# Splitting the halo copies of a depthwise convolution between two issuing engines, regrouping the channel sums, and writing out two loops

## The chip, the cores and the metric

One core of one Trainium2 chip. The metric is the device time of one execution of the program in microseconds (us). Engines are named as in the profile: PE is TensorE (PEld its weight loads), DVE is VectorE, ACT is ScalarE, POOL is GpSimd, SP is SyncE, which here only issues DMAs.

## What is computed

x has the shape (4, 64, 256, 64): batch, channels, rows T, columns F. In short:

```python
y = conv7x7_depthwise(ln_c(x)) + dw_b          # layer norm over channels first
y = layernorm_c(y) * ln_g + ln_b
y = (gelu(y @ w1.T + b1) @ w2.T + b2) * ls
x = x + y
t = tokens(x)                                  # (B, T*F, 64)
wx = batchnorm(layernorm(t) @ W.T)
ys = scan(lambda s, w: sigmoid(w + s @ V.T), 0, wx)   # along T*F
out = t + ys
```

## The kernel before

All 64 channels of all four batches lie in the SBUF tensor `field` (batches in two pairs, m = 0 and 1, seen as `inner[:, m, c]`, 264 columns a channel). The kernel is written engine by engine with hand-placed semaphores, so the order on each engine is the order in the source. It has four stages.

1. **First statistics.** Mean and mean square over the channels of pair 0. PE adds channels through an identity matrix into PSUM (`add_x`, L1255), ACT squares (`square_x`, L660), DVE adds the squares (`sum_x2`, L844), and `norm_x` (L906, L907) subtracts the mean and multiplies by the inverse deviation, eight channels a call.
2. **Convolution.** 32 turns of four channels, T0 to T15 for pair 0 and T16 to T31 for pair 1. For a channel, `conv` on PE does two products with the centre (L1281) and one with the halo (L1283), an fp32 product being two records, into one of four PSUM areas `conv_out`. ACT empties it twice (`keep_ring`: L674 keeps the value, L677 its square). SP loads the taps of a channel into one of four slots once the channel before in that slot is done (`conv_done`, L394). POOL copies the halo inside SBUF, four DMAs a turn (`halo_copy`, L380, two sides by two shifts) into one of three halo buffers, and adds four channels' squares per turn (L591, L595). During pair 0's turns the statistics of pair 1 are made: ACT issues a load of four channels after each of T0 to T7 (L371) and squares after T0 to T11, DVE sums x of channels 24 to 63 (`sum_x`, into the SBUF tile `x_chunk`) and all squares, while PE has already summed channels 0 to 23. Then `variance`, ACT's root (L666, placed between T12 and T13), `inverse` (L894) and `norm_x(1, j)`; T16 and T17 need `norm_x(1, 0)`. Between the normalisations DVE adds the convolution's results (`sum_conv`, into `bank_tw`) and reduces POOL's squares (L995), which POOL awaits before it adds those of T17, in its queue ahead of the halo of T21.
3. **Blocks.** 64 blocks of the two-layer network and the second norm, software-pipelined. It starts with `turn_y(0)` and T31 on PE, then `turn_y(1)` (L1324).
4. **Scan.** Ten warm-up and 32 main steps of four independent chains: PE multiplies (L1417), DVE adds (L1176), ACT applies the sigmoid (L801). POOL adds the states of 30 of the 32 steps to the tokens (L354), DVE the last two, and SP stores.

The loops of stages 2 and 4 are hardware loops (`rolled`): inside one, addresses come from a register.

## Time and profile before

| | |
|---|---|
| median of 3 runs | 739.47 us (737.29 to 740.72) |
| profiled execution | 741.58 us, span of its trace 739.8 us |
| busy share of the span | PE 92%, DVE 83%, ACT 66%, POOL 47% |
| chain that ended last | PE 72%, DVE 15%, DMA 7%, issue 3% |

A busy share is an average over stages that wait for different things, and a matmul's end is modelled, so 92% does not mean that PE is at its limit. Times in the trace are us from the start of its span; terms worked out from it are compared with the execution's own 741.58 us.

### The profile page before, as it was taken

How to read it: one execution, taken by the hardware profiler on the slowest of the kernel's cores; microseconds unless marked ns; L12 is line 12 of the kernel's file. 1: busy time of each engine (PE TensorE's matmuls, PEld its weight loads, DVE VectorE, ACT ScalarE, POOL GpSimd, SP SyncE). 2: the span in 40 equal slices, each digit the busy share in tenths (PEclk: the TensorE clock that was granted, in tenths of full speed). 3: DMA queues.
4: the chain of work that ended last, by engine and by line, in shares of the span. 5: the costliest groups of instructions: out<-in, count | busy, mean ns of one | idle time of the engine just before them, and what ended most of it. 6: DMA issues, size and time to landing. Idle time of an engine off the chain costs nothing.

```text
span 739.8 us, 11968 instructions
## 1 busy us (share of the span) xinstructions
PE 677.2 (92%) x2955; PEld 395.2 (53%) x2955; DVE 610.4 (83%) x1007; ACT 491.6 (66%) x852; POOL 345.4 (47%) x289
## 2 busy tenths in 40 slices
PE   6987889799999799999999999999999998799992
PEld 5876668577778534444444444444444433466661
DVE  5899799999983588888888888888888877888887
ACT  6445667355556587777777777777777774588872
POOL 1655668376988213233223322232223226029995
PEclk9998999899999999999999999999999999899997
DMA  9958897466777113444444444444445444739995
GB/s 372 381 129 205 230 237 191 122 176 189 203 192 196 51 43 101 120 149 135 142 132 146 139 144 131 141 146 138 135 130 155 137 139 171 300 155 347 420 396 202
DMA packets 77235, 136.19 MB, mean 184 GB/s; under 512 B 14832, under 2 KB 49200, under 8 KB 75904
## 3 DMA queue, kind: packets, MB, share of 16 engines
q1 hardware_dynamic: 69152, 121.26, 49.7%
q0 software_dynamic: 6880, 10.01, 6.2%
q10 hardware_dynamic: 1152, 4.33, 2.3%
q8 instruction: 21, 0.34, 0.2%
q14 instruction: 30, 0.25, 0.1%
HBM read 92.08 MB, written 33.80 MB: 170 GB/s over the span
## 4 chain that ended last, share of the span: by engine, by line
PE 72%; DVE 15%; DMA 7%; issue 3%; ACT 1%; POOL 1%; DVEq 0%; SPq 0%; ACTq 0%; POOLq 0%
PE bank_h L1334 16%; PE bank_oy L1366 15%; PE bank_h L1417 10%; PE bank_tw L1359 8%; PE bank_h L1281 7%; DMA arena<-in_taps 5%; DVE arena L844 4%; PE bank_oy L1255 4%; PE bank_oy L1324 4%; PE bank_tw L1316 4%; PE bank_h L1283 3%; DVE bank_tw L844 2%; DVE field L906 2%; DMA arena<-field 1%; DVE arena L354 1%
## 5 line engine op out<-in xcount | busy, mean ns | idle before, releaser
L611 POOL TENSOR_TENSOR arena<-t_var,half 128x8 f32<-128x8 f32 x64 | 105.7, 1652 | 260.5 <-DVE t_var L1040 260.5
L1281 PE MATMUL bank_h<-field,arena 128*128 (+1 forms) x512 | 139.8, 396 | 23.6 <-DMA arena<-in_taps 13.3
L746 ACT ACTIVATE arena<-bank_h,b_all 128x1024 f32<-128x1024 f32 x128 | 136.5, 1131 | 0.0
L1334 PE MATMUL bank_h<-y_t,w_c 64*128 64x512 f32 x512 | 127.5, 616 | 0.6 <-ACT arena L746 0.6
L1366 PE MATMUL bank_oy<-arena,w_s 128*64 128x512 f32 x512 | 124.0, 605 | 0.6 <-DVE arena L1104 0.6
L1281 PEld LDWEIGHTS bank_h<-field,arena 128*128 128x128 f32 x512 | 97.8, 196 | 48.6 <-issue 31.9
L674 ACT ACTIVATE field<-bank_h,dwb 128x256 f32<-128x256 f32 (+1 forms) x128 | 60.8, 475 | 75.8 <-PE bank_h L1283 75.5
L380 POOL DMA_DIRECT2D arena<-field x128 | 78.9, 622 | 49.8 <-PE bank_h L1283 27.9
L1176 DVE SCALAR_TENSOR_TENSOR bank_h<-field,bn,bank_h 128x256 f32<-128x256 f32 (+1 forms) x188 | 75.9, 459 | 13.2 <-PE bank_h L1417 12.2
L354 POOL TENSOR_TENSOR arena<-arena,field 128x1024 f32<-128x1024 f32 x30 | 69.5, 2383 | 25.4 <-ACT field L801 25.4
L1283 PE MATMUL bank_h<-arena 96*128 96x256 f32 x256 | 78.3, 387 | 0.0
L1104 DVE SCALAR_TENSOR_TENSOR arena<-bank_oy,cols,arena 128x512 f32<-128x512 f32 x64 | 48.0, 751 | 35.3 <-PE bank_oy L1366 34.9
L765 ACT ACTIVATE bank_tw<-bank_tw 128x512 f32<-128x512 f32 x62 | 36.1, 582 | 61.7 <-DVE t_sum L1056 61.6
L1024 DVE TENSOR_TENSOR arena<-field 128x512 f32<-128x512 f32 x64 | 70.9, 1107 | 7.2 <-PE bank_oy L1324 7.1
L1366 PEld LDWEIGHTS bank_oy<-arena,w_s 128*64 128x64 f32 x512 | 31.1, 136 | 85.0 <-issue 85.0
L591 POOL TENSOR_TENSOR arena<-arena 128x1024 f32<-128x1024 f32 x28 | 66.6, 2378 | 13.9 <-ACT arena L677 13.5
L1359 PE MATMUL bank_tw<-arena,w_diag 128*128 128x512 f32 x118 | 66.4, 644 | 0.3 <-ACT field L778 0.3
L1334 PEld LDWEIGHTS bank_h<-y_t,w_c 64*128 64x128 f32 x512 | 44.0, 186 | 41.9 <-issue 41.9
L1417 PE MATMUL bank_h<-field,v_diag 128*128 (+1 forms) x248 | 61.6, 391 | 4.0 <-ACT field L801 1.9
L801 ACT ACTIVATE field<-bank_h,bn 128x256 f32 (+1 forms) x128 | 55.4, 474 | 12.9 <-DVE bank_h L1176 12.8
L844 DVE TENSOR_TENSOR arena<-arena 128x1056 f32<-128x1056 f32 (+2 forms) x38 | 52.2, 1373 | 13.8 <-ACT arena L660 12.9
L677 ACT ACTIVATE arena<-bank_h,dwb 128x256 f32<-128x256 f32 (+1 forms) x128 | 60.0, 469 | 0.0
(143 smaller groups left out, 978.8 us busy)
## 6 DMA issues: line engine op xcount, KB each, us to landing
arena<-in_taps SPq DMA_DIRECT2D x128, 192.0 KB, 3.1
arena<-in_x_blocks SPq DMA_DIRECT2D x64, 256.0 KB, 2.6
t_dram<-arena SPq DMA_DIRECT2D x64, 256.0 KB, 3.0
arena<-t_dram SPq DMA_DIRECT2D x32, 512.0 KB, 6.3
out<-arena SPq DMA_DIRECT2D x32, 512.0 KB, 5.2
arena<-r_dram SPq DMA_DIRECT2D x120, 128.0 KB, 2.9
arena<-field POOLq DMA_DIRECT2D x128, 73.5 KB, 3.5
field<-in_xa SPq DMA_DIRECT2D x8, 1056.0 KB, 12.0
```

The costliest lines, as they stand in the source:

```text
L354: return eng.tensor_tensor(at, at, by_strip[:, strip], ALU.add)
L380: return eng.dma_start(halo[to:to + HALO_F * R_IN, k, :, to_at:to_at + HALO_RUN], slots_of[source:source + HALO_F * R_IN, m, bass.ds(2 * i ...
L611: pool.tensor_tensor(r, t_var[:, (k - 5) % 4, :].rearrange("p (t g) -> p t g", g=2), half[:].rearrange("p (t g) -> p t g", g=2), ALU.pow). ...
L746: nc.scalar.activation(hidden[:, kk % 2, q, :], bank_h[q][:], ACT.Gelu_apprx_tanh, bias=b1_all[:, q:q + 1]).then_inc(gelu_done, 1)
L844: return dve.tensor_tensor(out, a, b, ALU.add)
L1176: last = dve.scalar_tensor_tensor(to, wx, bn[:, 6:7], to, ALU.mult, ALU.add)
L1281: pe.matmul(conv_out[j], tap_ring[:, j, shift * P:(shift + 1) * P], strips[:, m, c, :, :, shift:shift + R_OUT], start=(shift == 0), stop=F ...
L1283: pe.matmul(conv_out[j], tap_ring[0:HALO, j, 2 * P:3 * P], halo_strips[:, group, j, :, :, 0:R_OUT], start=False, stop=True).then_inc(conv_ ...
L1334: last = pe.matmul(bank_h[q][:, g * BLOCK:(g + 1) * BLOCK], w1_c[gp, q * P:(q + 1) * P], y_t[gp, kk, :], start=True, stop=True)
L1359: pe.matmul(bank_w, w_diag[:], t_norm, start=True, stop=True).then_inc(wx_done, 1)
L1366: last = pe.matmul(bank_o[g * C:(g + 1) * C, :], w2_s[:, q, :], hidden[:, kk, q, g * BLOCK:(g + 1) * BLOCK], start=(q == 0), stop=(q == 1))
L1417: pe.matmul(pre[lane], v_diag[:], y, start=True, stop=True).then_inc(vy_done[lane], 1)
```

## The change

- The four halo copies of a turn are split: POOL keeps side 0, ACT issues side 1 (`load_right_halo`), two turns ahead, at the start of `keep_ring`, with waits of its own on `normed1` and `conv_done`, and a semaphore of its own that `conv` awaits.
- The late loads of x are issued after T0, T1, T3, T4, T5, T7, T8 and T9.
- PE sums channels 0 to 31 of pair 1 instead of 0 to 23, the last eight between T1 and T2, now into `bank_tw`. DVE sums 32 to 63 in additions of two channels (528 columns) into PSUM (`x_total`).
- `sum_conv(0, 0)` moves behind the variance, and the other sums and `norm_x(1, j)` are reordered.
- The four small setup products of PE move from behind T30 to behind T27, and `centre_weights` and the first `scale_y` on DVE move with them.
- Every `rolled` loop of convolution and scan is written out.

```diff
-ON_TENSOR = (C - LOAD, 24)
+X_TURNS = (0, 1, 3, 4, 5, 7, 8, 9)
+ON_TENSOR = (C - LOAD, C // 2)
-        x_sum = [means[0], bank_h[1][:, 512:512 + BOTH]]
+        x_sum = [means[0], bank_t[:, 0:BOTH]]
+        x_total = bank_tw[:, 0:2 * BOTH].rearrange("p (c q) -> p c q", c=2)
-                with rolled(eng, 1, F_IN, MAIN_STEP) as i:
+                for i in range(1, F_IN, MAIN_STEP):
-                for side in range(2):
-                    for shift in range(2):
-                        halo_copy(pool, side, shift, m, i, k % HALO_RING).then_inc(halo_in[k % HALO_RING], 16)
+                for shift in range(2):
+                    halo_copy(pool, 0, shift, m, i, k % HALO_RING).then_inc(halo_in[k % HALO_RING], 16)
+            def load_right_halo(turn):
+                if turn < NP * C // TAP_RING:
+                    act.wait_ge(normed1, (turn + 1) * TAP_RING)
+                    if turn >= HALO_RING:
+                        act.wait_ge(conv_done, (turn - HALO_RING + 1) * TAP_RING)
+                    m, i = divmod(turn * TAP_RING, C)
+                    for shift in range(2):
+                        halo_copy(act, 1, shift, m, i, turn % HALO_RING).then_inc(halo_right_in[turn % HALO_RING], 16)
             def keep_ring(m, g, half, i):
+                load_right_halo((m * C + g * GROUP + i) // TAP_RING + 2)
...
-                        late = g * GROUP + i
-                        if late < HALF:
-                            load_x(act, 1, HALF + late, SQUARES, x_late_in[late // SQUARES])
+                        turn = (g * GROUP + i) // TAP_RING
+                        if turn in X_TURNS:
+                            late = X_TURNS.index(turn)
+                            load_x(act, 1, HALF + late * SQUARES, SQUARES, x_late_in[late])
...
                 for c in range(start, end, SQUARES):
                     second_x(dve, c)
+                    pairs = [flat(inner[:, 1, k:k + 2]) for k in (c, c + 2)]
+                    if c == ON_TENSOR[1]:
+                        dve.wait_ge(x_part_kept, 1)
+                        link(add(x_total, pairs[0], pairs[1]))
+                    else:
+                        for pair in pairs:
+                            link(add(x_total, x_total, pair))
...
-            add_x(1, LATE_LOAD, ON_TENSOR[1] - LATE_LOAD, False, True)
+            add_x(1, LATE_LOAD, GROUP, False, False)
             pe.wait_ge(halo_zeroed, 1)
             conv(0, 0, 0, True)
             conv(0, TAP_RING, 1)
-            with rolled(pe, 2 * TAP_RING, 14 * TAP_RING, CONV_TURN) as i:
+            add_x(1, LATE_LOAD + GROUP, GROUP, False, True)
+            for i in range(2 * TAP_RING, 14 * TAP_RING, CONV_TURN):
...
-            with rolled(pe, 0, 15 * TAP_RING, CONV_TURN) as i:
+            for i in range(0, 12 * TAP_RING, CONV_TURN):
...
             last.then_inc(setup_pe, 1)
+
+            for t in range(28, 31):
+                conv(1, (t - 16) * TAP_RING, t)
```

Three places in the order of the engines. First DVE at the end of pair 1's sums of x: `arena` holds `x_chunk`, the sums of squares and `x_mean`, `bank_tw` holds `x_total` in the changed kernel. Before:

```order
L844 TENSOR_TENSOR arena<-arena,field 128x1056 [waits x_late_in6,x_late_in7,x_late_in5,square_summed]
L844 TENSOR_TENSOR arena<-arena,field 128x1056 [waits chain] x2
L844 TENSOR_TENSOR arena<-arena 128x528 [waits chain]
L844 TENSOR_TENSOR arena<-arena 128x264 [waits chain]
L844 TENSOR_TENSOR arena<-arena,bn_parts 128x264 [waits x_part_kept,chain]
L861 TENSOR_SCALAR arena<-arena 128x264 [waits chain]
L844 TENSOR_TENSOR bank_tw<-field 128x1024 [waits conv_kept,chain]
```

And now:

```order
L854 TENSOR_TENSOR bank_tw<-bank_tw,field 128x528 [waits x_late_in6,square_summed]
L854 TENSOR_TENSOR bank_tw<-bank_tw,field 128x528 [waits chain]
L854 TENSOR_TENSOR bank_tw<-bank_tw,field 128x528 [waits x_late_in7,chain]
L854 TENSOR_TENSOR bank_tw<-bank_tw,field 128x528 [waits chain]
L854 TENSOR_TENSOR arena<-bank_tw,bn_parts 128x264 [waits chain]
L854 TENSOR_TENSOR arena<-arena,bank_tw 128x264 [waits chain]
L870 TENSOR_SCALAR arena<-arena 128x264 [waits chain]
```

The additions that read and wrote SBUF now have one operand and the result in PSUM, and the sum of convolution results (the last row before) has left this place.

Second PE at the end of the convolution. Before, the setup products (`same_g`, `cols`) stand between T30, the last of the loop, and `turn_y(0)` (L1324):

```order
L1283 MATMUL bank_h<-arena 128x256
L102 REGISTER_ALU
L102 COMPARE_AND_BRANCH
L1307 MATMUL bank_oy<-arena,same_g 128x256 [waits consts,weights_in,normed1]
L1308 MATMUL bank_oy<-arena,same_g 128x64
L1310 MATMUL bank_oy<-cols,arena 128x1 x2
L1324 MATMUL bank_oy<-ident,arena 128x128 [waits y_scaled_ready,consts]
L1324 MATMUL bank_oy<-ident,arena 128x128 x3
L1281 MATMUL bank_h<-field,arena 128x256 [waits taps_in0,conv_kept,halo_in1,normed1]
```

Now they stand between T27 and T28:

```order
L1291 MATMUL bank_h<-arena 128x256
L1316 MATMUL bank_oy<-arena,same_g 128x256 [waits consts,weights_in,normed1]
L1317 MATMUL bank_oy<-arena,same_g 128x64
L1319 MATMUL bank_oy<-cols,arena 128x1 x2
L1289 MATMUL bank_h<-field,arena 128x256 [waits taps_in0,halo_right_in1,conv_kept,halo_in1,normed1]
```

So the answer of DVE to them (`w_diag`, `w_c`) is no longer awaited between T30 and T31.

Third DVE in a main step of the scan. Before, in the loop, the wait stands on an instruction of its own ahead of each addition:

```order
L1176 ISA [waits vy_done0]
L1176 SCALAR_TENSOR_TENSOR bank_h<-field,bn,bank_h 128x256
L1176 ISA [waits vy_done1]
L1176 SCALAR_TENSOR_TENSOR bank_h<-field,bn,bank_h 128x256
L1176 ISA [waits vy_done2]
```

Now it stands on the addition:

```order
L1185 SCALAR_TENSOR_TENSOR bank_h<-field,bn,bank_h 128x256 [waits vy_done0]
L1185 SCALAR_TENSOR_TENSOR bank_h<-field,bn,bank_h 128x256 [waits vy_done1]
L1185 SCALAR_TENSOR_TENSOR bank_h<-field,bn,bank_h 128x256 [waits vy_done2]
L1185 SCALAR_TENSOR_TENSOR bank_h<-field,bn,bank_h 128x256 [waits vy_done3]
```

The same holds for PE's and ACT's instructions of the scan and of the convolution's loops.

## Rows read from the trace of the kernel before

**Rows 1.** The chain that ended last, 36 to 275 us: start, us, what

```profile
51.62 6.34 DMA arena<-in_taps
...
177.67 2.35 POOL arena L595
...
181.81 3.66 DMA arena<-field
```

**Rows 2.** Waits of PE, 43 to 128 us: total, times, longest

```profile
PE bank_h L1281 <- DMA arena<-in_taps: 10.6, 11, 2.3
```

**Rows 3.** Timeline of PE: start, us, operation, count, idle time before and its releaser

```profile
33.05 10.84 PE L1255 MATMUL bank_h<-field,ident 128*128 128x264 f32 x48
...
46.01 1.10 PE L1281 MATMUL bank_h<-field,arena 128*128 128x256 f32 x4 [2.11 <-DMA arena<-field]
...
131.22 1.03 PE L1281 MATMUL bank_h<-field,arena 128*128 x4
...
132.51 1.03 PE L1281 MATMUL bank_h<-field,arena 128*128 x4
...
143.09 2.04 PE L1281 MATMUL bank_h<-field,arena 128*128 128x256 f32 x4 [5.21 <-ACT arena L677]
...
157.48 1.13 PE L1281 MATMUL bank_h<-field,arena 128*128 x4 [1.85 <-DMA arena<-field]
...
185.88 1.13 PE L1281 MATMUL bank_h<-field,arena 128*128 x4 [0.80 <-DMA arena<-field]
...
240.77 0.60 PE L1307 MATMUL bank_oy<-arena,same_g 128*128 128x256 f32 x2
...
245.22 0.63 PE L1324 MATMUL bank_oy<-ident,arena 128*128 128x128 f32 x4 [3.16 <-DVE arena L1024]
...
253.66 0.66 PE L1324 MATMUL bank_oy<-ident,arena 128*128 128x128 f32 x4 [0.93 <-ACT arena L677]
```

**Rows 4.** Groups of DVE by form, 57.6 to 146.6 us: busy, mean ns

```profile
L844 DVE TENSOR_TENSOR arena<-arena,field 128x1056 f32<-128x1056 f32 x8 | 19.4, 2419 | 0.3
...
L844 DVE TENSOR_TENSOR arena<-field 128x1056 f32<-128x1056 f32 x1 | 3.3, 3345 | 0.0
...
L844 DVE TENSOR_TENSOR bank_tw<-bank_tw,field 128x1024 f32<-128x1024 f32 x2 | 2.5, 1232 | 0.1
```

**Rows 5.** Timeline of DVE

```profile
128.27 4.09 DVE L844 TENSOR_TENSOR arena<-arena 128x528 f32<-128x528 f32 x2
...
144.67 1.81 DVE L894 RECIPROCAL bank_oy<-arena 128x264 f32<-128x264 f32 x1
```

**Rows 6.** Timeline of ACT

```profile
127.35 1.08 ACT L660 ACTIVATE arena<-field 128x1056 f32<-128x1056 f32 x1
...
141.79 0.42 ACT L666 ACTIVATE arena<-arena 128x264 f32<-128x264 f32 x1 [8.24 <-DVE arena L890]
```

**Rows 7.** Timeline of POOL

```profile
151.62 2.47 POOL L380 DMA_DIRECT2D arena<-field x4 [12.17 <-DVE field L907]
...
684.29 46.33 POOL L354 TENSOR_TENSOR arena<-arena,field 128x1024 f32<-128x1024 f32 x20
```

**Rows 8.** A group of the page: busy, mean ns, idle before and releaser

```profile
L674 ACT ACTIVATE field<-bank_h,dwb 128x256 f32<-128x256 f32 (+1 forms) x128 | 60.8, 475 | 75.8 <-PE bank_h L1283 75.5
```

**Rows 9.** DMA issues: KB each, median us to landing; then one group's issue in ns

```profile
arena<-field POOLq DMA_DIRECT2D x128, 73.5 KB, 3.5
field<-in_xa ACTq DMA_DIRECT2D x8, 528.0 KB, 4.6
...
L415 SPq DMA_DIRECT2D t_dram<-arena x64: 378/592/722, 302.5 to 622.3; - x64
```

**Rows 10.** Timeline of PE's weight loads in the scan, starts of three steps

```profile
691.45 1.59 PEld L1417 LDWEIGHTS bank_h<-field,v_diag 128*128 128x128 f32 x8 [0.42 <-ACT field L801]
...
693.34 1.59 PEld L1417 LDWEIGHTS bank_h<-field,v_diag 128*128 128x128 f32 x8 [0.29 <-issue]
...
695.50 1.59 PEld L1417 LDWEIGHTS bank_h<-field,v_diag 128*128 128x128 f32 x8 [0.57 <-issue]
```

More of the change, by code:

```diff
@@ L1 @@
-from contextlib import ExitStack, contextmanager
+from contextlib import ExitStack
 import concourse.bass as bass
@@ L96 @@
 RAW_COLS = HID + H + C + 2 * C + HID + H
-@contextmanager
-def rolled(eng, start, end, step):
-    with eng.Fori(0, (end - start) // step) as turn:
-        yield turn * step + start
 def build(nc, xa, x_blocks, taps, dw_b, ln_g, ln_b, w1t, b1, w2t, b2, ls, wt, vt, gamma, beta, out):
@@ L242, in build @@
         halo_in = [sem(f"halo_in{k}") for k in range(HALO_RING)]
+        halo_right_in = [sem(f"halo_right_in{k}") for k in range(HALO_RING)]
         x_in = [sem(f"x_in{k}") for k in range(2)]
@@ L327, in warm_steps @@
         def warm_steps(eng, body):
-            with rolled(eng, 0, WARM, WARM_STEP) as i:
+            for i in range(0, WARM, WARM_STEP):
                 for k in range(WARM_STEP):
@@ L399, in _ @@
                 load_x(sp, 1, k * LATE_LOAD, LATE_LOAD, x_in[k])
-            with rolled(sp, TAP_RING, C, TAP_RING) as i:
+            for i in range(TAP_RING, C, TAP_RING):
                 for k in range(TAP_RING):
                     load_taps(i + k, i + k, k)
-            with rolled(sp, 0, C, TAP_RING) as i:
+            for i in range(0, C, TAP_RING):
                 for k in range(TAP_RING):
@@ L703, in _ @@
                 square_x(n)
-            act.wait_ge(x_summed, 2)
-            nc.scalar.activation(x_part, x_sum[1], ACT.Copy).then_inc(x_part_kept, 1)
+            act.wait_ge(halo_zeroed, 1)
+            for turn in range(2):
+                load_right_halo(turn)
             for g in range(GROUPS):
@@ L718, in _ @@
                 keep_conv(1, g, g % 2)
-            with rolled(act, 2, GROUPS - 2, 2) as i:
+            for i in range(2, GROUPS - 2, 2):
                 for k in range(2):
@@ L1002, in _ @@
             dve.wait_ge(var_ready, 3)
+            norm_x(1, 5)
             sum_conv(1, 0)
-            norm_x(1, 5)
             sum_conv(1, 1)
-            sum_conv(1, 2)
             norm_x(1, 6)
             norm_x(1, 7)
-            sum_conv(1, 3)
+            for g in range(2, 4):
+                sum_conv(1, g)
             dve.wait_ge(normed1, NP * C)
@@ L1027, in scale_y @@
                                   ALU.mult).then_inc(y_scaled_ready, 1)
-            for n in range(AHEAD):
-                scale_y(n, n)
+            scale_y(0, 0)
+            sum_conv(1, 5)
+            sum_conv(1, 6)
+            scale_y(1, 1)
             sum_conv(1, GROUPS - 1, (0,))
```

36 lines of the change are left out of this document (14 added, 22 removed).

## The prediction

> **What bounds the kernel now.** I read the chain that ended last first, since it tells which engine holds the end in each stage. Up to about 100 us it hops from taps to products and back to taps: a load of taps landed after 6.34 us [rows 1], and PE waited for taps 11 times between 43 and 128 us, 10.6 us in all [rows 2]. From about 104 to 178 us it lies on DVE, then goes over one POOL addition and one halo copy to PE [rows 1] and stays on PE. So I read the timeline of PE next, for the places where it stands. A channel takes 1.30 us (131.22 to 132.51 [rows 3]), a turn 5.2. There are four places: 2.11 us for the first halo (46.01); 5.21 us at 143.09, put down to ACT; 1.85 us at 157.48 for the halo of T16; 3.16 us at 245.22 for DVE [rows 3]. The second is the one to understand. ACT had run dry too: its root at 141.79 came after 8.24 us of waiting for DVE's variance [rows 6], and PE had filled its four output areas. So DVE is late with the statistics of pair 1. What makes it late is in its groups: eight additions of x took 19.4 us, 2.42 each, and the first 3.3, while additions into `bank_tw` of almost the same size took 1.23 [rows 4]. The last two small ones, 528 and 264 columns, took 4.09 together [rows 5]. The additions with both inputs in SBUF stretch while POOL works; those with PSUM do not.
>
> **The change, part by part.** All times are on the axis of the trace.
>
> *First halo.* T0 needs four copies, and POOL's issues take 2.47 us for four, 0.62 each [rows 7]. With two on ACT, the last one is issued 1.2 us earlier, and T0 starts at 44.8 instead of 46.0 [rows 3]. DVE and ACT are ready for it. A rule in the Trainium skill weighs here ("DMA: Bandwidth & Descriptors", section on issuing engines not being separate DMA queues): issuing from several engines saves only the issuing time, the copies share the same 16 DMA engines. The sum above claims no more than that, so by the rule the split is worth this and the same 1.2 us once more at T16, and nothing per turn.
>
> *Eight more channels on PE.* 24 channels took 10.84 us [rows 3], so eight cost 3.6 us, between T1 and T2. PE's wait for taps there is of the same size: the load of 51.62 landed at 57.96 [rows 1], and the taps of T2 land while PE adds. Bounds: 3.6 lost if nothing is hidden, 2 gained if the waits that it fills also spare the slow clock behind them. I take 0.8 gained, nearer to hidden, as taps land in 6 us and four slots give PE only 3.9 of cover.
>
> *Late loads over ten turns.* The same eight loads of 528 KB that make the taps late; six of them still fall between T3 and T10. I take 0 for it. T12 then ends at 132.5 - 1.2 - 0.8 = 130.5.
>
> *DVE.* The old sums of x cost 19.4 + 3.3 + 4.1 = 26.8 us [rows 4, 5]. New are 15 additions of 528 columns, half of what took 1.23: 0.62 to 0.72, some 10 us, plus two small ones of 0.4. That frees 16 us. It cannot all be used: the variance needs ACT's square behind T11, which ended at 128.43 [rows 6] and now ends at 126.4. Behind it come one addition (1.3), two foldings and three small operations (1.9): variance at 129.6, where it was 141.8. ACT reaches the root only after T12, at about 131.4, and no longer waits; inverse until 133.6 (1.81 [rows 5]), `norm_x(1, 0)` until 138.4, as before it took from 146.5 to 151.2 [rows 5, 7]. Then the halo of T16: before, DVE's end to PE's start was 157.48 - 151.2 = 6.3, less 1.2 for two issues fewer: ready at 143.5. PE goes on without a stop: T13 to T15 are 3 x 5.2, so T16 starts at 130.5 + 15.6 = 146.1 instead of 157.48: **-11.4**. The 2.6 us between 143.5 and 146.1 cover an error in DVE's terms.
>
> *T16 to T30.* Before, 157.48 to 240.77 is 83.3 us for 78.0 of work [rows 3]; I keep its waits. DVE's chain of normalisations moves with the inverse by 146.5 - 133.6 = 12.9 us, less one more pair of sums ahead of the reduction (2 x 1.23): POOL's addition at 177.67 [rows 1] comes at 167.2. The halo of T21 behind it was awaited for 0.80 us [rows 3]; it lands at 10.5 + 1.2 = 11.7 us earlier, PE comes 11.4 earlier: stall 0.5. The other normalisations move by ten to thirteen us and PE by 11.4; before, none but the first was awaited. ACT now asks for them two turns ahead, which brings the need forward by 10.4; if one is late, ACT stops, and its four output areas let PE go on for 5.2. I count 0. The setup products come in here, 1.2 us. T30 ends at 146.1 + 83.3 - 0.3 + 1.2 = 230.3.
>
> *T31.* From the end of T30 to `turn_y(1)` were 240.77 to 253.66, 12.9 us [rows 3]: setup, DVE's answer, `turn_y(0)`, and T31 whose first channels run slower after the stop, as at 143.09 (2.04 instead of 1.03 us for four records). Now `scale_y(0)` is done before, so 0.63 + 5.2 + 1.0 for the last output = 6.8: `turn_y(1)` at 237.1, **-16.6**. The blocks have no edit and start behind it with the same chain.
>
> *ACT's part.* It issues two copies a turn more. An output and its square take about 0.475 each [rows 8], 3.8 us a turn, so 1.4 are left of 5.2: each issue may take 0.7 us. Its own issue is not in the trace. The nearest row with many runs of a kilobyte or less, the store into `t_dram` on SP, takes 0.38 to 0.72, median 0.59 [rows 9]. I take 0.5, hidden in ACT's waits for PE, 75.5 us over 128 channels [rows 8].
>
> *Scan.* The first step of each half was already written out, and its distance to the next is 1.89 us, then 2.16 in the loop (691.45, 693.34, 695.50 [rows 10]). So 30 steps lose 0.25 each, 7.5 us of states. But POOL's additions run without a gap: 20 in 46.33 us, 2.32 each, until 730.6 [rows 7]. Faster states do not make them faster. What is left are DVE's last two additions and the comparison, which now end before POOL, and the warm-up: -0.5 to -3, I take **-1.5**.
>
> The sum is 16.6 + 1.5 = 18.1 off 741.58 of the profiled execution: 723.5. That execution is 2.1 above the median of 739.47, so the median comes to **721.4 us**.
>
> **Rivals.**
>
> *(a) The forecast*, 717 to 727: chance 0.50.
>
> *(b) More than that.* Taps come earlier where half of the small copies leave POOL's queue and DVE is no longer in POOL's way. If half of the 10.6 us [rows 2] goes and the scan gives 3: 721.4 - 5.3 - 1.5 = 714.6. For it speaks that the waits for taps are the loads' contention; against it that the bytes are the same. Chance 0.20.
>
> *(c) A halo behind a load.* A page of the Trainium skill ("DMA: Bandwidth & Descriptors", on queues, rings and completion order) says that each DMA engine consumes an issuer's descriptors in ring order, so a copy that ACT issues behind its own x load waits for it; on POOL it had no load ahead. In rows: a load lands in 4.6 us median and a halo in 3.5 [rows 9], together 8.1, against 10.4 of lead, in which ACT also has the turn's waits. If the turns with loads lose 1 us each, 8 us of T12's end are gone: 721.4 + 8 = 729.4. It decides when load and halo together take over 10 us. If DVE's norms or ACT's look-ahead bind in T20 to T26 instead, the price is about the same. Chance 0.20, 727 to 735.7.
>
> *(d) Slower.* The copies have 24 x 8 short rows each. If ACT's issue takes not 0.5 but over 0.7 us it is no longer hidden, and a turn becomes 3.8 + 2d. The gain of 18.1 is eaten over 32 turns at 0.57 us a turn, which is d = 1.0; at d = 1.3 a turn takes 6.4, 32 x 1.2 = 38 us less what the slow turns of pair 0 hide (about 8 x 1.6): 721.4 + 25 = 746. Against it is the 0.59 above [rows 9]. Chance 0.06.
>
> *(e) No change.* The split and the written-out loops save what others hide, and DVE's freed time only moves the wait to taps: 736 to 743. For this T16 would have to stay at 157, though neither DVE nor ACT has then a reason. Chance 0.04.
>
> **How the numbers follow.** About 0.5% is what a measurement of this kernel can tell from no change. Faster by over 0.5% (below 735.8) are (a), (b) and (c): 0.90. Within it (e), 0.04; slower (d), 0.06. The range takes (a), most of (b) and two thirds of (c): 712 to 731. The bounds of the added channels (+4.4, -1.2) and of the scan (+1, -1.5) lie inside.
>
> **What would show it.** Right: T16 starts at 144 to 148 with no wait of ACT for DVE before the root; additions of 528 columns into `bank_tw` at 0.6 to 0.75 us without stretched ones; `turn_y(1)` at 235 to 240; scan steps at 1.9 us and POOL's last addition still the latest; ACT's issues at 0.3 to 0.6. Wrong: waits of PE for `arena<-field` in T3 to T11 show (c); ACT without idle time and PE waiting for L677 shows (d); turns of pair 0 at over 7 us show that the added products or the split made the taps later. What would make me wrong most easily is pair 0's pace, since every microsecond of it goes straight into T16.

## The result, and the profile after

Median of four runs 32,561.6 us (32,557.5 to 32,574.5) against 740.1 for the kernel before on the same chip; ratio 43.99, 95% interval 43.81 to 44.18. The prediction of 721.4 us, range 712 to 731, is wrong by a factor of 45, and no rival of it had a case of this kind.

The first view is the page of the profile after: engines' shares of the chain that ended last, the granted clock in 40 slices, and the costliest groups (busy, mean ns, idle before).

```profile
span 32561.7 us, 314183 instructions
...
PEclk9555555555555555555555555555555555555555
...
PE bank_tw L1462 30%; ACT field L832 14%; DVE bank_tw L1248 12%; DVEq L1248 10%; ACTq L832 8%; PE bank_h L1346 0%; PE bank_oy L1378 0%; DMA arena<-t_dram 0%; DMA out<-arena 0%; PE bank_h L1289 0%; PE bank_tw L1371 0%; ACT field L811 0%; DVE arena L350 0%; DMA arena<-in_taps 0%; PE bank_h L1291 0%
...
L1462 PE MATMUL bank_tw<-field,v_diag 128*128 x32766 | 9526.6, 360 | 20749.8 <-ACT field L832 20749.8
...
L832 ACT ACTIVATE field<-bank_tw,bn 128x2 f32 x16384 | 4317.3, 264 | 25961.0 <-DVE bank_tw L1248 25961.0
L1248 DVE SCALAR_TENSOR_TENSOR bank_tw<-field,bn,bank_tw 128x2 f32<-128x2 f32 x16384 | 3678.2, 224 | 26602.7 <-PE bank_tw L1462 26598.5
```

Three groups, on PE, ACT and DVE, have 74% of the chain that ended last, and none has a counterpart before: 16,384 = 256 x 64 single steps of the recurrence on two columns. They stand in branches at the end of each engine's program, under `If(good == 0)`. The fast scan runs four chains side by side, each started by ten warm-up steps; then DVE compares each chain's warmed-up start with the last state of the chain before it (`compare`). If the greatest difference is over `STATE_TOL`, 2^-21, `good` is 0 and the kernel repeats the second norm and the whole scan, step by step. In that part the granted clock is at 0.5, the lower of its two levels (1.2 GHz); PE is busy for 32% of the span. The timeline of the kernel after shows the switch:

```profile
729.34 1.22 DVE L1219 TENSOR_REDUCE flag_f<-arena 128x1 f32<-128x1024 f32 x1
...
731.34 0.14 DVE L1223 TENSOR_SCALAR flag<-flag_f 1x1 int32<-1x1 f32 x1
732.51 8.76 SPq L483 DMA_DIRECT2D arena<-t_dram  x8
```

The flag is there at 731.5, and SP loads tokens again. Up to that point the changed program needs 731.5 us, where the one before has its flag at 736.5:

```profile
736.34 0.14 DVE L1214 TENSOR_SCALAR flag<-flag_f 1x1 int32<-1x1 f32 x1
```

So there are two results to explain: a branch that costs 31,800 us, and some 5 us of gain where 18 were forecast.

**Why the branch is taken.** PE's groups in the scan, 650 to 712 us, after and then before:

```profile
L1429 PE MATMUL bank_h<-arena,v_diag 128*128 128x256 f32 x138 | 31.3, 388 | 0.7 <-DVE arena L1206 0.7
L1429 PE MATMUL bank_h<-field,v_diag 128*128 128x256 f32 x128 | 28.8, 387 | 0.0
```

```profile
L1417 PE MATMUL bank_h<-field,v_diag 128*128 x191 | 47.5, 391 | 3.0 <-ACT field L801 1.1
L1417 PE MATMUL bank_h<-arena,v_diag 128*128 128x256 f32 x37 | 9.4, 395 | 0.9 <-DVE arena L1197 0.9
```

The states of main steps lie in `field`, those of the warm-up (`state0`) in `arena`. Before, almost all of these records read `field`; after, more than half read `arena`. The source is in a function that the diff does not touch:

```python
def main_v(m, s, strip, f):
    if not isinstance(f, int):
        y = states_at(m, s, strip, f - 1)
    elif strip:
        y = states_at(m, s, strip - 1, F_IN - 1)
    else:
        y = state0[:, m, s, :]
```

It tells the first step of a strip from the others by the type of `f`: a number for step 0, a register's value inside the hardware loop. A chain's 32 main steps are two strips of 16. Written out, `f` is a number at every step, so each of the 15 steps behind a strip's first one multiplies the state from which the strip started instead of the previous one: in the first strip that is `state0`, in `arena`. The states change, the comparison finds them apart, and the repetition runs.

**Where the gain went.** I follow the fourth output of a turn (start of ACT's fourth `keep` in it, us):

| kernel | T0 | T2 | T12 | T15 | T30 | T31 |
|---|---|---|---|---|---|---|
| before | 51.5 | 68.2 | 132.7 | 155.8 | 241.0 | 252.8 |
| forecast | | | 130.5 | 146 | 230.3 | 236 |
| after | 51.9 | 70.2 | 135.8 | 157.6 | 242.4 | 248.0 |

T12 is 3 us later instead of 2 earlier, T12 to T15 took 21.8 instead of 23.1 where 15.6 was forecast, and only the last turn did what it should: 5.6 behind T30 instead of 11.8. The groups of DVE after, 57.6 to 146.6 us, answer to [rows 4], and its timeline to [rows 5]:

```profile
L854 DVE TENSOR_TENSOR arena<-arena 128x1056 f32<-128x1056 f32 x12 | 29.7, 2472 | 11.0 <-ACT arena L655 10.8
...
L854 DVE TENSOR_TENSOR bank_tw<-bank_tw,field 128x528 f32<-128x528 f32 x14 | 10.0, 716 | 0.5
L897 DVE TENSOR_TENSOR arena<-arena 128x264 f32<-128x264 f32 x1 | 3.1, 3124 | 0.0
```

```profile
132.50 4.64 DVE L854 TENSOR_TENSOR arena<-arena 128x1056 f32<-128x1056 f32 x3 [3.26 <-ACT arena L655]
137.17 3.12 DVE L897 TENSOR_TENSOR arena<-arena 128x264 f32<-128x264 f32 x1
140.33 0.43 DVE L898 SCALAR_TENSOR_TENSOR arena<-arena 128x264 f32<-128x264 f32 x1
```

The sums of x cost what was forecast, 0.716 us each. But the twelve sums of squares, the other additions with both inputs in SBUF, rose to 2.47 us; before, the same twelve were:

```profile
L844 DVE TENSOR_TENSOR arena<-arena 128x1056 f32<-128x1056 f32 x12 | 19.8, 1648 | 6.6 <-ACT arena L660 6.4
```

The variance is done at 141.1, not 129.6. The square of the mean, again with both inputs in SBUF, took 3.12 us for 264 columns. On ACT and PE the stop stays, with other names than in [rows 3, 6]; these are the timelines of ACT, then PE, after:

```profile
141.13 0.42 ACT L661 ACTIVATE arena<-arena 128x264 f32<-128x264 f32 x1 [4.50 <-DVE arena L899]
141.19 1.61 ACTq L376 DMA_DIRECT2D arena<-field  x2
```

```profile
45.61 1.10 PE L1289 MATMUL bank_h<-field,arena 128*128 128x256 f32 x4 [1.21 <-DMA arena<-field]
...
143.83 1.67 PE L1289 MATMUL bank_h<-field,arena 128*128 128x256 f32 x4 [2.33 <-ACT arena L683]
152.11 1.10 PE L1289 MATMUL bank_h<-field,arena 128*128 128x256 f32 x4 [1.17 <-ACT arena L683]
157.76 1.10 PE L1289 MATMUL bank_h<-field,arena 128*128 128x256 f32 x4 [0.21 <-DMA arena<-in_taps]
```

T16 starts at 157.76: nothing gained on the 157.48 of [rows 3]. Turn by turn, T13, T14 and T15 take 9.2, 8.3 and 4.3 us, where 5.2 each was forecast. In T13 ACT stands for the variance. In T14 it stands for the halo of T16, which it asks for two turns ahead: it issues the copies at 149.47, right behind DVE's first normalisation of pair 1 (until 149.39), after 5.26 us of idle time.

T0 to T12 differs by some us between traces of nearly the same program (80.8 us in the first experiment below, which alters one constant, and 83.9 here), so a single profile cannot place a gain of that size in pair 0.

### The profile page after: what moved, and what is told of

It reads as the page before. It is cut to its first block, busy times and chain, and to the rows that moved or that the text cites. A ratio compares the mean times of both kernels' runs of the same rounds, so it can differ in the third digit from the quotient of the medians.

```text
span 32561.7 us, 314183 instructions
## 1 busy us (share of the span) xinstructions
PE 10475.9 (32%) x36379; PEld 8722.9 (27%) x36379; DVE 4497.7 (14%) x17812; ACT 4885.5 (15%) x17364; POOL 478.1 (1%) x353
## 4 chain that ended last, share of the span: by engine, by line
PE 32%; issue 23%; ACT 14%; DVE 12%; DVEq 10%; ACTq 8%; DMA 1%; POOL 0%; SPq 0%; POOLq 0%
PE bank_tw L1462 30%; ACT field L832 14%; DVE bank_tw L1248 12%; DVEq L1248 10%; ACTq L832 8%; PE bank_h L1346 0%; PE bank_oy L1378 0%; DMA arena<-t_dram 0%; DMA out<-arena 0%; PE bank_h L1289 0%; PE bank_tw L1371 0%; ACT field L811 0%; DVE arena L350 0%; DMA arena<-in_taps 0%; PE bank_h L1291 0%
## 5 line engine op out<-in xcount | busy, mean ns | idle before, releaser
L1462 PE MATMUL bank_tw<-field,v_diag 128*128 x32766 | 9526.6, 360 | 20749.8 <-ACT field L832 20749.8
L1462 PEld LDWEIGHTS bank_tw<-field,v_diag 128*128 128x128 f32 x32766 | 8204.6, 311 | 22071.9 <-issue 22068.4
L832 ACT ACTIVATE field<-bank_tw,bn 128x2 f32 x16384 | 4317.3, 264 | 25961.0 <-DVE bank_tw L1248 25961.0
L1248 DVE SCALAR_TENSOR_TENSOR bank_tw<-field,bn,bank_tw 128x2 f32<-128x2 f32 x16384 | 3678.2, 224 | 26602.7 <-PE bank_tw L1462 26598.5
L1328 PE MATMUL bank_tw<-ident,arena 128*128 128x128 f32 x512 | 110.5, 355 | 648.3 <-DMA arena<-t_dram 648.2
L1328 PEld LDWEIGHTS bank_tw<-ident,arena 128*128 128x128 f32 x512 | 77.7, 180 | 782.3 <-DMA arena<-t_dram 747.6
L1455 PE MATMUL bank_tw<-ident,arena 128*128 128x128 f32 x256 | 71.3, 433 | 343.9 <-POOL arena L638 343.9
L1458 PE MATMUL bank_oy<-arena,w_diag 128*128 128x512 f32 x128 | 132.7, 1140 | 49.9 <-DVE arena L1241 49.9
L1455 PEld LDWEIGHTS bank_tw<-ident,arena 128*128 128x128 f32 x256 | 45.7, 216 | 369.5 <-POOL arena L638 369.5
L1289 PE MATMUL bank_h<-field,arena 128*128 128x256 f32 x512 | 137.5, 391 | 19.6 <-DMA arena<-in_taps 11.0
L635 POOL TENSOR_TENSOR arena<-t_var,half 128x8 f32<-128x8 f32 x64 | 104.7, 1636 | 1142.5 <-DVE t_var L1049 1142.5
L606 POOL TENSOR_TENSOR arena<-t_var,half 128x8 f32<-128x8 f32 x64 | 105.7, 1651 | 260.8 <-DVE t_var L1049 260.8
L1289 PEld LDWEIGHTS bank_h<-field,arena 128*128 128x128 f32 x512 | 96.9, 194 | 42.5 <-issue 19.4
```

Source lines behind the costliest of these rows:

```text
L606: pool.tensor_tensor(r, t_var[:, (k - 5) % 4, :].rearrange("p (t g) -> p t g", g=2), half[:].rearrange("p (t g) -> p t g", g=2), ALU.pow). ...
L635: pool.tensor_tensor(t_r[:, 0, 0:2 * BT], t_var[:, 0, :], half[:], ALU.pow).then_inc(pool_step, 1)
L832: nc.scalar.activation(one_at(r, strip, f, q), bank_t[:, 0:NP], ACT.Sigmoid, bias=bn[:, 7:8]).then_inc(re_state, 1)
L1248: dve.scalar_tensor_tensor(bank_t[:, 0:NP], one_at(r, strip, f, q), bn[:, 6:7], bank_t[:, 0:NP], ALU.mult, ALU.add).then_inc(re_pre, 1)
L1289: pe.matmul(conv_out[j], tap_ring[:, j, shift * P:(shift + 1) * P], strips[:, m, c, :, :, shift:shift + R_OUT], start=(shift == 0), stop=F ...
L1328: last = pe.transpose(bank_t[:, t * P:(t + 1) * P], tile[:, t * P:(t + 1) * P], ident[:])
```

## The experiments

Ratios are to the kernel before on the same chip, with their 95% interval; times of turns are those of the fourth output, as in the table above.

**First four: the branch, the scan, the issuer.** The changed kernel with

```diff
-STATE_TOL = 2.0 ** -21
+STATE_TOL = 1e30
```

> The changed kernel with one constant raised: STATE_TOL, the difference between the states that the warm-up reached and the states that the chains before them ended with, is 1e30 instead of 2^-21. The step-by-step repetition of norm and scan behind the comparison is then taken only if the difference is not a number. Theory R (the 32.5 ms are that repetition and nothing else): its trace ends the flag at 731.5 us, 5 us before the kernel before, so 734 to 737 us. Theory N (some state is not a number): still about 32,560 us. Theory S (the main part itself is slow unless profiled): anything above 745.

Measured: 732.54 us, ratio 0.986 (0.980 to 0.993). Its states are still not the recurrence's. Second, the changed kernel with `rolled` back in the two loops of the scan only:

> The changed kernel with the scan's two loops, warm-up and main, as hardware loops again; the tolerance is 2^-21. Theory W (the written-out scan is what makes the states differ): the repetition is not taken, about 736 us, with steps of 2.14 us. Theory U (the sums, halos or order of the convolution change or spoil the values): 32,560 us as the changed kernel.

Measured: 729.11 us in a single run, no repetition. Third, the kernel before with only these two loops written out:

> The kernel before with nothing changed but the scan's two loops written out. Theory W: about 32,570 us. Theory U: the repetition is not taken; then it is the scan's part of the change alone: main steps at 1.85 to 1.9 us, but POOL's additions still last, so 737 to 740 us, 0 to 3 less than before.

Measured: 32,970 us, ratio 44.45 (44.26 to 44.65). The written-out scan alone causes the 32 ms, and everything else of the change is innocent of it. Fourth, the kernel of the first experiment with all four halo copies on POOL:

> The changed kernel with STATE_TOL 1e30 and all four halo copies issued by POOL again. In the changed kernel's trace an issue on ACT takes 0.79 us, and PE waited for ACT 6.5 us in five places. Theory A (ACT's issues cost more than they give): 3 to 7 us faster than e1, PE's waits for ACT gone. Theory T (the loss lies in taps and DVE): within 2 us of e1.

Measured: 733.21, ratio 0.989 (0.983 to 0.994), the same as with the split, as theory T has it. But the way there differs: T12 to T15 took 15.7 us (134.3 to 150.0) instead of 21.8. Two stops are gone. ACT has no halo of T16 to wait for in T14 (5.2 us, not 8.3). And it waits 1.4 us for the variance instead of 4.5: in this trace the mean's square, at 135.28, took 0.43 us and met no addition of POOL, whose next one stands behind four issues and starts at 138.65. T15 to T30 then took 89.3 instead of 84.1. The timelines of POOL and PE show the place where it was given back, T21's halo, which stands on POOL behind an addition that waits for DVE's reduction, as in the chain of [rows 1]. PE's row names no releaser, but POOL's four issues for T21 run from 176.00 to 178.46, right behind that addition:

```profile
173.68 2.37 POOL L592 TENSOR_TENSOR arena<-arena 128x1024 f32<-128x1024 f32 x1 [9.10 <-DVE arena L1006]
```

```profile
181.69 1.43 PE L1291 MATMUL bank_h<-field,arena 128*128 128x256 f32 x4 [3.54 <-issue]
```

**The change as it was meant.**

```diff
-                if not isinstance(f, int):
+                if not isinstance(f, int) or f:
                     y = states_at(m, s, strip, f - 1)
```

> The changed kernel with one condition altered: PE's main step reads the first state of its strip's predecessor only at step 0 and the previous state at every other step, as the hardware loop did. Theory W (the 32 ms are the repetition, taken because the written-out scan reads the strip's start state at every step): the repetition is not taken and the time is 727 to 734 us, ratio 0.982 to 0.992, much like the same kernel without the repetition (732.5). Rival R (something else in the written-out code disturbs the states): the repetition stays and the time is about 32,500 us. Rival S (the scan was quicker because its products no longer waited for the previous state; with the dependence back it is slower than rolled): 736 to 742.

Measured: 734.85 us (732.18 to 737.37), ratio 0.9875 (0.984 to 0.991), no repetition. Theory W holds to the end: one condition is worth 31,800 us. In the profile 247 of the records in 650 to 712 us read `field` again:

```profile
L1429 PE MATMUL bank_h<-field,v_diag 128*128 128x256 f32 x247 | 55.4, 387 | 0.0
L1429 PE MATMUL bank_h<-arena,v_diag 128*128 128x256 f32 x27 | 6.6, 394 | 0.7 <-DVE arena L1206 0.7
```

The same on the kernel before, the scan's loops alone:

> The kernel before with the scan's loops written out and the same condition altered; nothing else. Forecast of the prediction's scan term: -0.5 to -3 us, so 737 to 740.5 against 740.8, because POOL's additions bound the end. Rival F (the written-out steps lead to states earlier by 7.5 us and the end follows): 733 to 735. Rival R: repetition taken, about 33,000 us.

Measured: 742.93, ratio 0.998 (0.995 to 1.002): no gain that can be told from none. From DVE's aggregation of the batch norm (at 631.40 before) to the flag, the stretch took 105.1 us before, 105.0 here, 104.6 in the mended kernel. DVE's steps did get faster, 4 x 0.447 = 1.79 us a step without a gap, against 2.15 from start to start. These are the timelines of DVE before (two steps, the last two additions) and of this kernel:

```profile
722.10 1.75 DVE L1176 SCALAR_TENSOR_TENSOR bank_h<-field,bn,bank_h 128x256 f32<-128x256 f32 x4 [0.39 <-PE bank_h L1417]
724.25 1.75 DVE L1176 SCALAR_TENSOR_TENSOR bank_h<-field,bn,bank_h 128x256 f32<-128x256 f32 x4 [0.39 <-PE bank_h L1417]
726.83 6.01 DVE L354 TENSOR_TENSOR arena<-arena,field 128x1024 f32<-128x1024 f32 x2 [0.83 <-ACT field L801]
```

```profile
679.84 34.91 DVE L1176 SCALAR_TENSOR_TENSOR bank_h<-field,bn,bank_h 128x256 f32<-128x256 f32 x78
715.49 16.16 DVE L354 TENSOR_TENSOR arena<-arena,field 128x1024 f32<-128x1024 f32 x2 [0.74 <-ACT field L801]
```

DVE reaches its last two additions 11.3 us earlier (1.1 of it from the stages before) and then needs 16.16 us for them instead of 6.01. They have both inputs in SBUF, and POOL is adding too. Taken one by one, with POOL's additions beside them:

```profile
715.49 15.02 DVE L354 TENSOR_TENSOR arena<-arena,field 128x1024 f32<-128x1024 f32 x1 [0.74 <-ACT field L801]
730.43 1.21 DVE L354 TENSOR_TENSOR arena<-arena,field 128x1024 f32<-128x1024 f32 x1
```

```profile
687.77 41.65 POOL L354 TENSOR_TENSOR arena<-arena,field 128x1024 f32<-128x1024 f32 x18
```

The first addition of DVE ends 1.1 us behind POOL's last one (729.42), the second takes 1.21 us. POOL's own follow each other every 2.31 us throughout, as before (2.32). DVE's second one ends 2.2 us behind POOL's last, however early the first starts: 732.84 for 730.62 before, 721.68 for 719.47 with the scan in loops, 731.65 for 729.42 here, 714.72 for 712.50 in the fastest kernel below. So POOL's chain of additions sets the end of the scan, in the loop and written out.

**The tail.** The mended kernel with the setup products behind T30 again and DVE's order there as before:

> The mended changed kernel with the setup products put back behind the last but one turn and DVE's last sums, scale and inverse in the order of before. Theory T (the tail's order is a gain of its own that came as forecast): slower than the mended kernel by 5 to 6 us, the stop of PE ahead of the last turn at 3 us again (the fourth output of the last turn 11 to 12 us behind the one before, against 5.7). Rival (the stop is hidden because DVE is now early in pair 1): within 1 us of the mended kernel.

Measured: 738.35, ratio 0.992 (0.988 to 0.995), 3.5 us slower than the mended one, where 5 to 6 were expected; the two intervals overlap a little. The last turn's fourth output comes 12.7 us behind T30's, against 5.6, and so it is in all traces: 5.6 with the new order, 10.1 to 12.7 with the old one. The tail is a gain of its own.

**What stretches DVE.** The mended kernel with POOL's additions of squares in T2 to T15 cut to one column:

> The mended changed kernel with POOL's additions of squares in turns 2 to 15 of the first pair cut to one column of each channel, so most of the first pair's squares are left out of its second variance. Theory P (POOL's work stretches every addition of DVE with two SBUF inputs; taking the sums of x off them only moved the stretch onto the sums of squares): DVE's twelve sums of squares of 1056 columns between 57 and 147 us take 1.3 to 1.6 us each instead of 2.47, the variance ends 5 to 10 us earlier, T16 starts 0 to 5 us earlier (ACT's look-ahead may then bind), time 722 to 731. Rival (the stretch comes from something else, such as waits for ACT's squares counted into the additions): the sums stay at 2.2 to 2.5 us and the time stays.

Measured: 728.83, ratio 0.979 (0.975 to 0.983), 6 us faster than the mended one. DVE's sums of squares, 57.6 to 146.6 us, in the mended kernel and in this one:

```profile
L854 DVE TENSOR_TENSOR arena<-arena 128x1056 f32<-128x1056 f32 x12 | 29.9, 2491 | 14.1 <-ACT arena L655 14.0
```

```profile
L858 DVE TENSOR_TENSOR arena<-arena 128x1056 f32<-128x1056 f32 x12 | 16.1, 1342 | 17.9 <-ACT arena L659 17.9
```

From 2.49 to 1.34 us each. The variance is done at 134.9 instead of 143.0, and T12 to T15 takes 17.3 us instead of 21.8: T13 falls from 9.2 to 5.3, T14 still takes 7.1. Here a rule of the Trainium skill fits ("SBUF — State Buffer", section on who interferes with whom): a DVE instruction with two SBUF inputs contends with a GpSimd instruction that reads SBUF, and whichever issues first blocks the other for its whole length, while DVE with at most one SBUF input, outside its 2-port modes, is left alone. The trace agrees: 0.716 us in the mean for an addition of 528 columns into the PSUM total, a mean of 1.34 to 2.49 for 1056 columns without PSUM, and the 15.02 us above. There DVE was not let in between POOL's additions either, but only behind the last of a chain without gaps. Additions are not the only ones that can be held: in the repeat of the fastest kernel below, an operation with one tensor as its input took 2.43 us instead of 0.30, beside an addition of POOL from 120.86 to 123.21:

```profile
120.94 2.43 DVE L871 TENSOR_SCALAR arena<-arena 128x264 f32<-128x264 f32 x1
```

So no work need be left out; the total can move. The mended kernel with

```diff
+        square_total1 = bank_all[:, 2 * BOTH:4 * BOTH].rearrange("p (c q) -> p c q", c=2)
...
+                if m:
+                    parts = [square_at(k)[:, a:a + 2] for k in ((n - 1, n) if piece == 1 else (n,)) for a in (0, 2)]
...
+                    for part in parts[:-1]:
+                        link(add(square_total1, square_total1, part))
```

(`bank_all` is `bank_tw` and `bank_oy` in one; the mean of pair 1 is squared from PSUM too.)

> The mended changed kernel with DVE's running total of the second pair's squares moved from SBUF to two slots in PSUM (each sum of 1056 columns becomes two of 528 with one operand in PSUM), and the mean squared with one operand in PSUM; nothing is left out. Theory P (an addition with both inputs in SBUF stretches beside POOL, one with PSUM does not): no addition of 1056 columns is left at 2.5 us, the 528-column ones take 0.72 each also for the squares, the mean's square 0.4 instead of 3.1, variance done within 3 us of ACT's last square, T12 to T16 about 22 us instead of 27, time 0.978 to 0.983 of before. Rival (the time is set by ACT's squares or by the taps, not by DVE): T12 to T16 stays at 27 and the ratio at 0.987.

Measured: 725.30 us (722.14 to 729.51), ratio 0.976 (0.972 to 0.980), 17 us below before; of the kernels that leave nothing out, none was clearly faster. Its DVE groups, 57 to 147 us, and its timeline at the variance:

```profile
L855 DVE TENSOR_TENSOR bank_all<-bank_all,arena 128x528 f32<-128x528 f32 x26 | 18.6, 715 | 13.0 <-ACT arena L656 12.4
```

```profile
126.29 1.47 DVE L855 TENSOR_TENSOR bank_all<-bank_all,arena 128x528 f32<-128x528 f32 x2 [4.71 <-ACT arena L656]
...
129.19 0.43 DVE L909 TENSOR_TENSOR arena<-arena,bank_all 128x264 f32<-128x264 f32 x1
...
130.12 0.30 DVE L911 TENSOR_SCALAR arena<-arena 128x264 f32<-128x264 f32 x1
```

The variance is done 4.2 us behind ACT's last square (3 were expected), T12 to T15 takes 17.3 us, and T16 starts at 147.43. That is 12.0 us earlier than in the mended kernel. Of it 4.5 arise between T12 and T15, where DVE's share shows, and 8.0 before T12, where single profiles scatter; the medians differ by 9.5.

**Issuer and order of the normalisations, with DVE no longer late.** The same with all halos on POOL:

> The kernel of the run before this one with all four halo copies of a turn on POOL again, so ACT has no look-ahead to wait for. Theory L (ACT's look-ahead of two turns stops ACT at T14 and costs what DVE's earlier variance gives): T12 to T16 comes to 16 to 19 us, ratio 2 to 5 us below the run before, 0.972 to 0.980. Rival G (given back at T21, whose halo stands on POOL behind an addition that waits for DVE's reduction): a stop of 2 to 4 us near T21 and the same time within 1 us.

Measured: 733.50, ratio 0.987 (0.983 to 0.991), 8 us slower. Both theories missed. T12 to T15 is the same (17.1): T14 falls from 7.0 to 5.2 us without ACT's look-ahead, T13 and T15 together rise by 1.6. The loss has no one place. T0 to T12 took 83.9 us, against 77.7 with the split and 81.6 in that kernel's repeat below. With the first normalisation of pair 1 split in two, and the reduction ahead of four sums:

> The kernel of the run before this one, and DVE normalises the first four channels of the second pair first and takes the reduction of the squares ahead of four sums instead of behind two of them. If the halo of T16 or of T21 is what PE still waits for: 1 to 4 us faster than the run before, no stop at T16 or T21. Rival: neither binds, within 1 us.

Measured: 730.22, ratio 0.982 (0.978 to 0.986): 3 us faster than the run before it. Its T0 to T12 was even longer (86.8), so the gain in the profile, 2.4 us between T12 and T31, lies behind it. The squares' total in PSUM in the kernel before (in it the sums of the conv's outputs, which start earlier there, overwrite part of that total, so pair 1's variance is another):

> The kernel before with the second pair's squares totalled in PSUM and nothing else of the change. Theory P: the 16 sums of squares come out of DVE's stretch but the eight sums of x with both inputs in SBUF stay at 2.4 us or take over some of it; DVE earlier by 5 to 12 us at the variance, T16 earlier by 3 to 8 us, ratio 0.988 to 0.996. Rival (the sums of x alone make DVE late): T16 stays at its place, ratio 0.998 to 1.002.

Measured: 742.24, ratio 0.998 (0.996 to 1.001), the rival's figure. Theory P missed: the variance is 0.5 us earlier than before and T16 1.0. Its eight sums of x still took 15.7 us of 19.4, and T12 to T15 21.2: one of the two families out of SBUF is not enough, in either kernel.

**What sets the pace of pair 0.** A repeat of the best kernel as control:

> The kernel with the squares' total in PSUM once more, unchanged. It was 0.976 of before; expected 0.972 to 0.981, T12 between 129 and 136 in its profile.

Measured: 727.22, ratio 0.979 (0.975 to 0.982). Against it, the eight moved channels ahead of T0:

> The kernel with the squares' total in PSUM, and the eight moved channels of x added ahead of T0 with the other 24. Theory C (the additions between T1 and T2 cost 3.7 us, or 5.4 where the wait for taps ahead of them has halved the granted clock, and hide nothing): T0 starts 2.5 to 3.6 us later, T2 0 to 2 us earlier, same time within 2 us or up to 2 us faster, because ahead of T0 the first halo hides 1 to 2 us of them. Rival H, the prediction's (between T1 and T2 they are hidden in the wait for T2's taps): 3 us slower.

Measured: 726.32, ratio 0.979 (0.975 to 0.984). The time is the same, and neither theory has its figures. The starts on PE show why: T0 starts 2.0 us later (47.60 for 45.59), T2 only 0.5 later (61.06 for 60.52). With the additions gone from between T1 and T2, PE waits for taps instead, 1.59 us for those of T1's last channel and 0.70 for T2's first. So more than half of their 3.72 us is hidden in that place. PE's timelines of the control, of before (no additions in this place) and of the mended kernel say the same, and how far it can go wrong:

```profile
56.96 3.72 PE L1276 MATMUL bank_all<-field,ident 128*128 128x264 f32 x16
60.52 1.03 PE L1301 MATMUL bank_h<-field,arena 128*128 128x256 f32 x4
```

```profile
60.53 1.58 PE L1281 MATMUL bank_h<-field,arena 128*128 x4
```

```profile
60.66 5.43 PE L1264 MATMUL bank_tw<-field,ident 128*128 128x264 f32 x16
65.93 1.03 PE L1289 MATMUL bank_h<-field,arena 128*128 128x256 f32 x4
```

Over the fourteen traces with the additions in this place T2 starts at 60.5 to 66.8 us. Where PE had waited at most 0.9 us for the taps of T1's last channel (five traces), they took 3.72 us and T2 starts by 62.0; behind a wait of 1.7 us or more (nine traces, all four with POOL as issuer in pair 0 among them), they took 3.9 to 5.6 and T2 starts at 63.7 or later. The late loads from T2 on:

> The same kernel with the eight late loads of x issued in T2 to T9 instead of in T0, T1, T3 to T5 and T7 to T9. Theory D (the loads issued in T0 and T1 stand ahead of the taps of T1 on the DMA engines): the taps of T1's last channel are no longer awaited, or under 0.6 us, the additions behind them run at a granted clock of 1, T2 comes 1 to 4 us earlier and T12 too; 1 to 4 us faster. Rival: the waits only move to T2 to T10, within 1 us.

Measured: 726.67, ratio 0.978 (0.975 to 0.982). The taps of T1's last channel were awaited 0.43 us, but T2 starts no earlier (61.13), as the control had no wait there either. The waits of PE for taps between 45 and 140 us are 10.5 us, in the control 9.4: they only moved. POOL as issuer of the right halos in pair 0 only:

> The same kernel with the right halos of the first pair issued by POOL and those of the second pair by ACT. Theory I (the 8 us between ACT and POOL as issuer arise in pair 0, by four more copies on POOL's queue beside the taps): 6 to 9 us slower than the control, T12 at 134 or later. Rival J (they arise in pair 1): within 1 us of the control. Rival N (the 8 us were the scatter of the taps' landing, not the issuer): within 3 us either way.

Measured: 730.82, ratio 0.984 (0.980 to 0.988), 3.6 us slower; the intervals overlap, so it is not shown how much of the 8 us arises in pair 0. Last, half of the taps' columns from T2 to T15, the other half of each product then taking old values:

> The control kernel with the taps of T2 to T15 loaded in half their columns (96 KB a channel instead of 192); the first pair's convolution from T2 on then multiplies by old values in the other half. Theory B (pair 0 is bound by the bytes it moves: about 17.4 MB in 80 us at 217 GB/s, before and after the change): 3.8 MB less in T0 to T12, so 18 us less at the same rate, down to PE's own 62.4 plus the additions and T1's wait: T0 to T12 in 66 to 71 us instead of 81.6, waits for taps under 3 us in it; after T12 DVE or ACT binds, total 9 to 15 us under the control, 711 to 718. Rival O (latency and order: each load lands about 4 us after its issue whatever its size): T0 to T12 stays above 77 us and the total within 3 us of the control.

Measured: 720.88 on another chip, ratio 0.971 (0.968 to 0.974), 6 us faster than the control. The windows of the stretch 52 to 132 us (busy of PE, PEld, DVE, ACT, POOL, then clock, DMA share, GB/s), of before, of the control, of this kernel:

```profile
52.00:132.00 80.00, 68.54 (x284) 54.51 (x283) 72.31 (x41) 50.49 (x107) 55.63 (x59) 0.96 0.87 217
```

```profile
52.00:132.00 80.00, 70.37 (x295) 56.82 (x294) 63.07 (x69) 50.58 (x108) 40.59 (x35) 0.96 0.86 216
```

```profile
52.00:132.00 80.00, 72.15 (x318) 60.42 (x317) 67.53 (x75) 53.78 (x115) 43.61 (x37) 0.98 0.68 168
```

T2 to T12 took 58.5 us instead of 67.5. A pure limit by bytes would give 15 us less (13.45 MB moved from 50 to 130 us for 17.32), so theory B missed by about half; of 6.0 us of waits for taps 2.7 lie in T1, whose taps are whole. The control exceeds PE's own 52 us by 15.5, and the bytes left out hold 9 of them. Rival O is wrong too: a load of taps landed after 2.8 us in the median (64 to 130 us) instead of 4.2. So bytes and the time of a single load shrank together, and these runs do not separate them, nor the share of the bytes still moved.

Part of the scatter between profiles has a visible place. In the mended kernel the taps of T1's last channel were awaited 3.14 us; in the kernel with the total in PSUM, 0.88. The windows of PE there (busy, clock, DMA share, GB/s), mended first:

```profile
52.00:58.00 6.00, 2.40 (x11) 0.94 0.95 253
58.00:62.00 4.00, 4.00 (x10) 0.50 0.13 36
62.00:66.00 4.00, 4.00 (x15) 0.74 0.94 234
```

```profile
52.00:58.00 6.00, 4.55 (x20) 1.00 0.94 262
58.00:62.00 4.00, 4.00 (x20) 1.00 0.78 230
```

Behind the wait the granted clock is 0.50, the lower level (1.2 GHz); the sixteen records of the moved channels, which follow there, take 5.43 us instead of 3.72. T2 comes 4 us later. Why the DMA share is 0.13 there is not shown; beside the same additions in the other kernel it is 0.78.

## Why the prediction was wrong

- **"So 30 steps lose 0.25 each"** is the step that failed, in the scan's term: it took the written-out steps for the same steps without the loop. They were other steps, with another operand. The term was -1.5 us, and what was added is 31,800 us. It could have been read without a run: the source of `main_v` asks for the type of `f`, and in the main steps of the first strip PE's product reads `field` before and `arena` after. I had read the loop's distance in time, not its operands.
- **Scan, rest of the term.** That steps become faster (1.79 us) and POOL's additions do not was right. The end moved 0.1 to 0.5 us in the stretch, not 1.5: the sentence that DVE's last two additions "now end before POOL" was wrong. They end 2.2 us behind it, before and after.
- **"That frees 16 us" on DVE.** The saving on x was right (0.716 us, 10.7 in all). But I took the square's addition at 1.3 and the mean's square inside 1.9: both stretch beside POOL, to 2.47 and 3.12. Before, POOL met mostly the sums of x ([rows 4]: 2.42 us, against 1.65 for the squares); with those gone it meets the squares. Variance 141.1 for 129.6; part of it is T12's own delay. This is 4.5 us of T12 to T15, as the runs with POOL's additions cut and with the total in PSUM show.
- **"ACT's part", waits.** An ACT stopped by a late halo was priced in T16 to T30, not at T14, where its look-ahead asks for T16 and the turn took 8.3 us for 5.2. POOL's order in the fourth run took that stop away and met the one at T21.
- **T12 at 130.5.** Measured 135.8 after, 137.7 mended, 129.7 to 138.3 in the others with all their taps; before 132.7. The term for the eight channels was taken as one number, 0.8 us gained, where the runs have a spread wider than the bounds that I gave: T2 starts at 60.5 to 66.8 us for 60.53 before, so nothing to 6 us are lost. The loss goes with how long the taps of T1's last channel are awaited, and with the clock behind that wait. The first halo gave 0.4, not 1.2: PE at 45.61 for 46.01 [rows 3].
- **T16 at 146.1.** Measured 157.76 after. With the total in PSUM 147.43 (149.84 in its repeat): near the forecast, behind an edit that this change does not have, and with T14 still at 7.0 us.
- **T31.** Right in the profiles: 5.6 us behind T30 for 11.8. In the medians it is worth 3.5 us.
- **ACT's issue.** Taken 0.5, limit 0.7; measured 0.79 (0.789 to 1.447), POOL 0.62. Rival (d) did not come, though its condition was met: a turn of pair 0 takes 6.5 to 7 us and hides it, and in pair 1 T16 to T30 took 79.2 us for 77.8, 1.2 of it the setup products. Rival (c), a halo behind a load, did not show either: PE waited for halos twice between 43 and 250 us, 1.5 us in all, and landing went from 3.5 to 3.7 us. Of the rule that stands beside it in the prediction (the Trainium skill, "DMA: Bandwidth & Descriptors", on queues, rings and completion order) the trace shows no cost here: between T3 and T11 PE waited for no halo.
- **Taken together,** the change as meant stands at 0.9875 of before, where the sum had 0.976: -9 us for -18. With the PSUM total it is 0.976 and 0.979. That this is the forecast's figure is luck: the scan gave nothing, and an edit that the sum did not have stands in for terms that it had too large.

## What to carry to other kernels

When a hardware loop is written out, the loop variable changes its type; look for each place that asks for the type, and compare operands, not only counts and times, of the steps before and after. A kernel with a test and a slow branch at its end has a second possible time: ask of every edit whether it can change what is tested. And where additions stretch beside POOL, count all that share the condition (here both inputs in SBUF) before crediting the removal of one family.

## What was not expected of the hardware

- One addition of 128 x 1024 with both inputs in SBUF took 15.02 us on DVE beside a chain of POOL's additions without a gap, and the next, behind the chain, 1.21 us. POOL's came every 2.31 us throughout. An earlier start bought nothing.
- A small copy of 24 x 8 short runs cost ACT 0.79 us to issue and POOL 0.62. With DVE out of the way, ACT was still the better issuer by 6 to 8 us (0.976 and 0.979 to 0.987); where and why is open.
- The same kernel, measured twice, had T2 at 67.4 and 65.9 but T12 at 129.7 and 133.4, with a mean granted clock of 1.00 and 0.96 from 50 to 130 us. A single profile of pair 0 does not show a gain of 3 us.
